# The conditioning products of the front stage are moved into TensorE's pause, and idle stretches are filled with products nobody reads

## The chip, the cores and the metric

One Trainium2 chip, all 8 cores, which lie on two dies of four. Every core runs the same program on its own inputs and the cores don't speak to each other. The metric is the time of the slowest core in microseconds (us). Two runs of the kernel before gave 425.86 and 428.89 us, the median is 427.38 us.

## The reference, cut to what matters

Two transformer layers on x of 4 batches x 512 tokens x 128 features. Each layer is conditioned by a vector c of its batch:

```python
mod = (silu(c) @ wmod).reshape(B, 6, 1, 128)          # wmod: 128 x 768, one per layer
sa, ca, ga, sb, cb, gb = mod[:, 0] ... mod[:, 5]      # ga, gb: absolute value at least 0.25
h = layernorm(x) * (1 + ca) + sa
x = x + ga * attention(h)       # layer 0: path attention, 32 heads of 8; layer 1: softmax attention, 16 heads of 64
h = layernorm(x) * (1 + cb) + sb
x = x + gb * ffn(h)             # blockwise FP4-rounded activations and weights
```

Layer 0's attention needs, ahead of its recurrence over tokens, q, k, v, a sigmoid gate beta, and a direction w: a low-rank product of h (through 32 features), a causal convolution of 3 taps, SiLU, a rotation by cos and sin of a position angle, and a division by the norm over the 8 features of each head. Everything is in fp32.

## The kernel before, in words

Core n holds batch n // 2. The whole of layer 0 is done twice, once on each core of a pair; layer 1 is halved by query tokens. The program is a row of stages (`start`, `sweep`, `path_attention`, `project_out0`, `feed_forward`, `full_attention`, `feed_forward`, `store`). Each stage is one block: every engine has its own hand-written list of instructions, ordered against the others by semaphores alone, and at the end of a block all engines meet, so the next stage starts when the last engine of this one has drained. There is no planner; the order in the source is the order on each engine.

The change touches only `start` (L245 to L521), features on the partitions and 512 tokens on the free axis. Its TensorE list before:

- `modulation(0)` (L355): the 128x384 product of layer 0's first three conditioning vectors, into the PSUM bank `pm`. VectorE needs two of them for h.
- the transposes of h (L384), the low-rank product (L388), then alternately `project` (q, k, beta; banks `q0` and `q1`, L361) and `widen` (four products into `wide0` and `wide1`, L367), whose results VectorE convolves (L496 to L498).
- `values(0)` and `values(1)` (L374), both into the bank `vp`, the second after ScalarE has read the first (`v_read`).
- two transposes that build the `expand` matrices (L405), the sums of squares per head (L411, from ScalarE's squares L464 of VectorE's w), VectorE's reciprocal (L514, L515), and the spreading of the reciprocals (L420) into the four banks `four`, which VectorE multiplies onto `keep_bw` (L521).
- `modulation(1)`, `(2)` and `(3)`: the other conditioning vectors of both layers. All four go to the same bank `pm`, so each waits until ScalarE's `copy_mod` (L430) has read the one before.

`four` is one PSUM tile of four banks, `tp`, `lowp`, `q0`, `q1`. ScalarE works through: copies of hT and low, q, k, beta, the sine table, four SiLUs of the convolutions (L455), two copies of v (L458), `expand` (L461), two squares (L464), and at the end `copy_mod(0)` to `copy_mod(3)` with the two copies of k to `keep_moved` (L471) between them. The vectors of `modulation(1)` to `(3)` are used in later stages only.

The next stage, `sweep`, runs 8 steps over the tokens of a chunk for two groups of heads: VectorE multiplies (L568), TensorE sums over features (L635), VectorE multiplies and subtracts (L577 to L590), GpSimd and TensorE do the keys and logits beside it.

Semaphores in the functions below: `mod_done` counts modulation products, `mod_copied` their copies, `conv_ready` finished convolutions, `q_read` the banks of `project` that ScalarE has read.

A product in fp32 stands as two MATMUL records in the trace, a transpose as one.

Of the kernel before, what the change touches and what calls it, by code (L numbers as in the profile page):

```python
# [29 lines left out]
LAYERS = 2  # L30
# [6 lines left out]
NG = H0 // HG  # L37
# [137 lines left out]
class Names:  # L175
# [11 lines left out]
    def sem(self, name):  # L187
        return self.ctx.enter_context(self.nc.semaphore(f"{self.stage}_{name}"))
# [56 lines left out]
def start(nc, a, keep):  # L245

    with ExitStack() as ctx:
        m = Names(nc, ctx, "start")
        cond, cond_act = m.sb("cond", [P, LAYERS]), m.sb("cond_act", [P, LAYERS])
        cond_wide = m.sb("cond_wide", [P, LAYERS, P])  # L250
        wmod = m.sb("wmod", [P, LAYERS, 6 * D])
# [7 lines left out]
        hT = m.sb("hT", [P, T])  # L259
# [9 lines left out]
        pm, wide0, wide1, vp = (m.ps(n, [P, 512]) for n in ("pm", "wide0", "wide1", "vp"))  # L269
        four = m.ps("four", [P, TT, 512])  # L270
        tp, lowp, q0, q1 = (four[:, k, :] for k in range(TT))
        wide, qb = [wide0, wide1], [q0, q1]
        sem = m.sem
        wmod_in = [sem(f"wmod_in{k}") for k in range(3)]
        cond_in, x_in, ident_in, table_in, proj_in, same_in = (sem(n) for n in (
# [11 lines left out]
        MODS = 3 * D  # L287

        with nc.Block() as block:
# [58 lines left out]
            @block.tensor  # L348
            def _(pe):
                def modulation(k):  # L350
                    layer, half = k // 2, k % 2
                    if k:
                        pe.wait_ge(wmod_in[min(k, 2)], 16)
                        pe.wait_ge(mod_copied, k)
                    nc.tensor.matmul(pm[:, 0:MODS], cond_wide[:, layer, :], wmod[:, layer, half * MODS:(half + 1) * MODS],  # L355
                                     start=True, stop=True).then_inc(mod_done, 1)

                def project(n, j, k):
                    if k >= 2:
                        pe.wait_ge(q_read, k - 1)  # L360
                    nc.tensor.matmul(qb[k % 2][:], w["qkvb"][:, n, j * P:(j + 1) * P], hT[:], start=True, stop=True)\  # L361
                        .then_inc(q_done, 1)

                def widen(n):
                    if n >= 2:
                        pe.wait_ge(conv_ready, n - 1)
                    nc.tensor.matmul(wide[n % 2][:], w["w2T"][:, CONV[n] * P:(CONV[n] + 1) * P], low[:],  # L367
                                     start=True, stop=True).then_inc(wide_done, 1)

                def values(half):  # L370
                    if half:
                        pe.wait_ge(v_read, 1)
                    for t in range(2):
                        ins = nc.tensor.matmul(vp[:, t * 2 * P:(t + 1) * 2 * P], hT[:, (2 * half + t) * P:(2 * half + t + 1) * P],  # L374
                                               w["qkvb"][:, 2, :], start=True, stop=True)
                    ins.then_inc(v_done, 1)

                pe.wait_ge(wmod_in[0], 16)
                pe.wait_ge(wide_ready, 1)
                modulation(0)  # L380
                pe.wait_ge(ident_in, 16)
                pe.wait_ge(h_ready, 1)
                for t in range(TT):
                    ins = nc.tensor.transpose(tp[:, t * P:(t + 1) * P], h[:, t, :], keep["ident"][:])  # L384
                ins.then_inc(hT_done, 1)
                pe.wait_ge(proj_in, 16 * 5)
                pe.wait_ge(hT_ready, 1)
                nc.tensor.matmul(lowp[0:LOWR, :], w["w1T"][:], hT[:], start=True, stop=True).then_inc(low_done, 1)  # L388
                project(0, 0, 0)
                project(0, 1, 1)  # L390
                pe.wait_ge(low_ready, 1)
                widen(0)
                widen(1)
                project(1, 0, 2)
                project(1, 1, 3)
                widen(2)
                project(3, 0, 4)
                project(3, 1, 5)
                widen(3)
                values(0)  # L400
                values(1)
                pe.wait_ge(same_in, 16)
                pe.wait_ge(keep["placed"], NG + 1)
                for g in range(NG):
                    ins = nc.tensor.transpose(tp[:, g * P:(g + 1) * P], quad[:, g, :, :].rearrange("p b h -> p (b h)"), keep["ident"][:])  # L405
                ins.then_inc(expand_done, 1)
                pe.wait_ge(conv_ready, 3)
                pe.wait_ge(sq_ready, NG)
                for b in range(TT):
                    for g in range(NG):  # L410
                        ins = nc.tensor.matmul(wide[0][b * NG * HG:(b + 1) * NG * HG, 0:P], quad[:, g, b, :],  # L411
                                               sq[:, g, b * P:(b + 1) * P], start=(g == 0), stop=(g == NG - 1))
                ins.then_inc(norm_done, 1)
                pe.wait_ge(inverse_ready, 1)
                pe.wait_ge(expand_ready, 1)
                pe.wait_ge(q_read, 3 * NG)
                for g in range(NG):
                    for b in range(TT):
                        rows = slice(b * NG * HG, (b + 1) * NG * HG)
                        ins = nc.tensor.matmul(four[:, b, g * P:(g + 1) * P], expand[rows, g, :], squares[rows, :],  # L420
                                               start=True, stop=True)
                    ins.then_inc(norm_done, 1)
                for k in range(1, 2 * LAYERS):
                    modulation(k)

            @block.scalar
            def _(act):
                def copy_mod(k):
                    act.wait_ge(mod_done, k + 1)
                    nc.scalar.copy(keep["mod"][:, k // 2, k % 2 * 3:k % 2 * 3 + 3, :].rearrange("p a b -> p (a b)"),  # L430
                                   pm[:, 0:MODS]).then_inc(mod_copied, 1)

                act.wait_ge(cond_in, 16)
                nc.scalar.activation(cond_act[:], cond[:], ACT.Silu).then_inc(cond_ready, 1)
                act.wait_ge(hT_done, 1)
                nc.scalar.copy(hT[:], tp[:]).then_inc(hT_ready, 1)
                act.wait_ge(low_done, 1)
                nc.scalar.copy(low[:], lowp[0:LOWR, :]).then_inc(low_ready, 1)
                for g in range(NG):
                    act.wait_ge(q_done, g + 1)  # L440
                    nc.scalar.mul(keep["seen"][g][:, 0:C, :], qb[g][:].rearrange("p (c i) -> p i c", i=C), SCALE0)\
                        .then_inc(q_read, 1)
                for g in range(NG):
                    act.wait_ge(q_done, NG + g + 1)
                    nc.scalar.copy(keep["k"][g][:], by_place(qb[g][:])).then_inc(q_read, 1)
                for g in range(NG):
                    act.wait_ge(q_done, 2 * NG + g + 1)
                    nc.scalar.activation(placed(beta[:, g, :]), by_place(qb[g][:]), ACT.Sigmoid, bias=w["bt_b"][:, g:g + 1])\
                        .then_inc(q_read, 1)
                for k in (1, 0):  # L450
                    act.wait_ge(angles_ready[k], 1)
                    nc.scalar.activation(cos_sin[:, k, :], angle[:, k, :], ACT.Sin).then_inc(tables_ready, 1)
                for n in range(4):
                    act.wait_ge(conv_ready, n + 1)
                    nc.scalar.activation(cv[:, CONV[n], :], cv[:, CONV[n], :], ACT.Silu).then_inc(silu_ready, 1)  # L455
                for half in range(2):
                    act.wait_ge(v_done, half + 1)
                    nc.scalar.copy(keep["v"][:, 2 * half:2 * half + 2, :, :].rearrange("p t g f -> p (t g f)"), vp[:])\  # L458
                        .then_inc(v_read, 1)
                act.wait_ge(expand_done, 1)  # L460
                nc.scalar.copy(expand[:].rearrange("p g f -> p (g f)"), tp[:, 0:NG * P]).then_inc(expand_ready, 1)  # L461
                for g in range(NG):
                    act.wait_ge(w_raw, g + 1)
                    nc.scalar.activation(sq[:, g, :], keep["w"][g][:].rearrange("p i c -> p (i c)"), ACT.Square).then_inc(sq_ready, 1)  # L464
                act.wait_ge(h_ready, 1)
                act.wait_ge(q_read, 2 * NG)
                for k in range(2 * LAYERS):
                    copy_mod(k)
                    if k < NG:

                        nc.scalar.copy(keep["moved"][k][:], keep["k"][k][:])  # L471

            @block.vector
            def _(vec):
# [1038 lines left out]
```

## Time and profile before

| | |
|---|---|
| runs shown | 425.86 and 428.89 us, median 427.38 |
| profiled execution, own time | 428.81 us |
| its span, slowest core (core 3) | 427.0 us |
| spans of the 8 cores | 419.1 to 427.0 us |
| busy share in core 3 | TensorE 81%, VectorE 77%, ScalarE 45%, GpSimd 38% |
| mean granted TensorE clock by core | 0.884 (core 3) to 0.911 |
| `start` in core 3 | from the first instruction to 50.16 us |
| `sweep` in core 3 | 50.16 us to about 113 us |

### The profile page before, as it was taken

Reading aid. Unit: us, or ns where it says so; the run is one execution under the profiler, and the core shown is the slowest. Engines: PE = TensorE matmul, PEld = TensorE weight load, DVE = VectorE, ACT = ScalarE, POOL = GpSimd, SP = SyncE. Lnnn points to the kernel's source line nnn. Section 1 sums busy time; section 2 is a strip of 40 time slices with the busy share of each in tenths; the row PEclk is TensorE's granted clock in tenths of the full one; section 3 lists DMA queues with packets and bytes.
Section 4 is the critical chain, followed back from the end, with each engine's and each line's share of the span. In section 5 each row is a group of like instructions: output and inputs, shape, how many; then the busy total and the mean of one; then the engine's idle time right before and its main releaser. Section 6 shows DMA issues by size and latency. Waiting matters only on the chain. (4 is left out here: it accounts for less than half of the span.)

```text
span 427.0 us, 7887 instructions; the slowest of 8 cores (419.1 to 427.0 us)
## 1 busy us (share of the span) xinstructions
PE 347.6 (81%) x2804; PEld 198.8 (47%) x2804; DVE 328.4 (77%) x765; ACT 190.2 (45%) x546; POOL 161.1 (38%) x195
## 2 busy tenths in 40 slices
PE   1684676775699899999999999567779989998775
PEld 0222244442566556655565555333545455555533
DVE  3786299999786988988887788487746767867584
ACT  1175100003277678878886783031103466564121
POOL 6991256672379969675341480010010000000000
PEclk9995599999855899999999999658969999999859
DMA  6920000000000000000000000000000000000000
GB/s 174 283 109 0 3 0 0 0 2 0 0 3 2 2 2 3 2 2 2 2 3 3 2 2 2 0 2 0 2 0 0 0 2 1 2 0 2 0 2 13
DMA packets 3754, 6.69 MB, mean 16 GB/s; under 512 B 1611, under 2 KB 2635, under 8 KB 3499
## 3 DMA queue, kind: packets, MB, share of 16 engines
q1 hardware_dynamic: 3603, 5.92, 4.7%
q0 software_dynamic: 112, 0.26, 0.4%
q8 instruction: 23, 0.38, 0.3%
q14 instruction: 16, 0.13, 0.1%
HBM read 6.05 MB, written 0.13 MB: 14 GB/s over the span
## 5 line engine op out<-in xcount | busy, mean ns | idle before, releaser
L819 PE MATMUL path_s<-keep_z,path_bdq 64*64 64x8 f32 (+62 forms) x504 | 76.6, 421 | 2.3 <-ACT keep_prob L895 2.3
L811 PE MATMUL path_z<-keep_z,path_bdh 64*64 64x8 f32 (+61 forms) x496 | 71.9, 415 | 3.8 <-DVE path_bdq L751 3.8
L746 DVE COPY keep_probT<-path_t 128x128 f32<-128x128 f32 (+3 forms) x128 | 56.4, 482 | 14.7 <-PE path_t L829 14.6
L895 ACT ACTIVATE keep_prob<-path_s,path_nmax 128x8 f32<-128x8 f32 (+42 forms) x128 | 61.0, 479 | 11.9 <-DVE path_nmax L917 10.1
L917 DVE TENSOR_REDUCE path_nmax<-path_s 128x1 f32<-128x8 f32 (+42 forms) x128 | 54.8, 428 | 4.4
L883 ACT COPY keep_z<-path_z 128x8 f32<-128x8 f32 (+61 forms) x124 | 44.2, 370 | 23.4 <-PE path_z L811 20.7
L829 PE MATMUL path_t<-keep_ident,keep_prob 128*128 128x128 f32 x320 | 53.7, 301 | 0.7 <-DVE keep_probT L746 0.7
L829 PEld LDWEIGHTS path_t<-keep_ident,keep_prob 128*128 128x128 f32 x320 | 35.7, 148 | 24.1 <-issue 13.8
L811 PEld LDWEIGHTS path_z<-keep_z,path_bdh 64*64 64x64 f32 x496 | 30.9, 154 | 27.5 <-issue 15.4
L635 PE MATMUL sweep_v<-keep_probT,keep_same 128*128 128x512 f32 (+7 forms) x64 | 28.3, 569 | 18.5 <-DVE keep_probT L568 18.5
L751 POOL TENSOR_TENSOR path_bdh<-keep_seen,keep_same 128x256 f32<-128x256 f32 x31 | 26.7, 862 | 38.7 <-PE path_s L819 29.0
L819 PEld LDWEIGHTS path_s<-keep_z,path_bdq 64*64 64x64 f32 x504 | 30.6, 152 | 4.6 <-ACT keep_prob L895 3.4
L618 POOL TENSOR_TENSOR sweep_kprod<-keep_moved,keep_w 128x64 f32<-128x64 f32 (+6 forms) x14 | 18.9, 1348 | 33.4 <-DVE keep_moved L590 16.8
L1341 POOL COPY att_wide<-att_rinv 128x256 f32<-128x256 f32 x8 | 3.2, 400 | 73.4 <-DVE att_rinv L1377 73.4
L1322 ACT ACTIVATE att_prob<-att_s,att_nmax 128x512 f32<-128x512 f32 x32 | 21.7, 683 | 19.8 <-DVE att_nmax L1373 19.8
L751 POOL TENSOR_TENSOR path_bdq<-keep_seen,keep_same 128x256 f32<-128x256 f32 x31 | 27.1, 875 | 0.0
L605 ACT COPY keep_z<-keep_moved 128x512 f32<-128x512 f32 x4 | 4.1, 1136 | 51.0 <-DVE keep_moved L590 51.0
L895 ACT ACTIVATION_READ_ACCUMULATOR keep_prob<-path_s,path_nmax 128x1 f32 x128 | 25.1, 196 | 0.0
L846 PE MATMUL path_o<-keep_probT,keep_v 128*32 128x128 f32 (+3 forms) x640 | 24.5, 287 | 0.3 <-DVE keep_probT L746 0.3
L635 PEld LDWEIGHTS sweep_v<-keep_probT,keep_same 128*128 128x128 f32 x64 | 11.0, 206 | 26.8 <-DVE keep_probT L568 21.2
L915 DVE COPY path_s<-keep_lg 128x8 f32<-128x8 f32 x128 | 20.6, 161 | 3.2 <-PE path_s L819 2.0
L1373 DVE TENSOR_REDUCE att_nmax<-att_s 128x2 f32<-128x1024 f32 x16 | 19.5, 1221 | 4.3 <-PE att_s L1237 4.2
(238 smaller groups left out, 658.8 us busy)
## 6 DMA issues: line engine op xcount, KB each, us to landing
keep_wqkvT<-in_wqkvT SPq DMA_DIRECT2D x1, 1536.0 KB
keep_wg<-in_wg SPq DMA_DIRECT2D x1, 704.0 KB
start_qkvb<-in_qkvb SPq DMA_DIRECT2D x1, 512.0 KB, 5.8
keep_b_v<-in_b_v SPq DMA_DIRECT2D x1, 512.0 KB
keep_woT<-in_woT SPq DMA_DIRECT2D x1, 512.0 KB
start_wmod<-in_wmod SPq DMA_DIRECT2D x2, 192.0 KB, 6.3
start_wmod<-in_wmod SPq DMA_DIRECT2D x1, 384.0 KB, 7.1
keep_wd<-in_wd SPq DMA_DIRECT2D x1, 352.0 KB
```

Of the source, the lines that this page charges most:

```text
L635: ins = nc.tensor.matmul(ps_v[g][:, lo:c0 + BANK, :].rearrange("p c n -> p (c n)"), keep["same"][:], prod[g][:, lo:c0 + BANK, :].rearrange ...
L746: nc.vector.tensor_copy(probT[r][kb % 2][:, 0:j, i % BCH, :], ps_t[n % 2][:, 0:j * P].rearrange("p (j f) -> p j f", f=P))\
L751: return eng.tensor_tensor(dst[:].rearrange("p c (h d) -> p c h d", d=HD), src[:, :, k * BCH:(k + 1) * BCH].rearrange("p d c -> p c d").un ...
L811: ins = nc.tensor.matmul(ps_z[n % 2][rows, 0:C * i], bdh[r][i // BCH % 2][rows, i % BCH, :], now[rows, :], start=True, stop=True)
L819: ins = nc.tensor.matmul(ps_s[n % 3][rows, 0:C * i], bdq[r][i // BCH % 2][heads, i % BCH, :], now[heads, :], start=True, stop=True)
L829: ins = nc.tensor.transpose(ps_t[n % 2][:, j * P:(j + 1) * P], prob[r][i % BCH][:, j * P:(j + 1) * P], keep["ident"][:])
L846: ins = nc.tensor.matmul(ps_o[q0:q0 + QH * HD, (r * OCH + at) * QH * C:(r * OCH + at + BCH) * QH * C] .rearrange("p (c f) -> p c f", c=BCH ...
L883: nc.scalar.copy(z[r][(i + 1) % 2][:, 0:C * i], ps_z[n % 2][:, 0:C * i]).then_inc(z_copied, 1)
L895: nc.scalar.activation(prob[r][i % BCH][:, 0:size(i)], ps_s[n % 3][:, 0:size(i)], ACT.Exp, bias=nmax[:, col:col + 1], accum_out=rsum[:, co ...
L915: nc.vector.tensor_copy(ps_s[n % 3][:, C * i:size(i)], lg[r][:, C * i:size(i)]).then_inc(own_in, 1)
L917: nc.vector.tensor_reduce(nmax[:, col:col + 1], ps_s[n % 3][:, 0:size(i)], AX_X, ALU.max, negate=True).then_inc(max_done, 1)
L1322: nc.scalar.activation(prob[n % 2][k][:], ps_s[n % 2][:, k, :], ACT.Exp, bias=nmax[:, n, k:k + 1], accum_out=rsum[:, n, k:k + 1]).then_inc ...
```

## The change

It stands in TensorE's and ScalarE's lists of `start` alone.

- Each modulation product gets its own bank: `pm`, `lowp`, `wide1`, `q0`. The wait for the copy of the one before goes.
- `modulation(1)` to `(3)` move from the end of the list to between `values(0)` and `values(1)`. The second waits for the fourth convolution (`wide1` read), the third until all of `project`'s banks are read.
- The wait for the third convolution ahead of the sums of squares goes (the fourth has been waited for earlier), and the wait for `q_read` ahead of the spreading becomes one for the two copies that read `lowp` and `q0`.
- Products whose results are never used are added: one of 384 columns into `q1` after `modulation(0)`; and with `busy(bank)`, the identity with hT, 512 columns: one after `modulation(3)`, one after the `expand` transposes, two at the end into `vp`, after ScalarE has read it the second time.
- ScalarE copies modulations 1 and 3 between its two copies of v, and 0 and 2 after the squares; the two copies to `keep_moved` come last.

```diff
@@ start @@
+        mod_bank = [pm, lowp, wide1, q0]
@@ tensor: modulation(k) @@
                         pe.wait_ge(wmod_in[min(k, 2)], 16)
-                        pe.wait_ge(mod_copied, k)
-                    nc.tensor.matmul(pm[:, 0:MODS], cond_wide[:, layer, :], wmod[...],
+                    nc.tensor.matmul(mod_bank[k][:, 0:MODS], cond_wide[:, layer, :], wmod[...],
+                def busy(bank):
+                    nc.tensor.matmul(bank, keep["ident"][:], hT[:], start=True, stop=True)
                 modulation(0)
+                nc.tensor.matmul(q1[:, 0:MODS], cond_wide[:, 0, :], wmod[:, 0, 0:MODS], start=True, stop=True)
...
                 values(0)
+                modulation(1)
+                pe.wait_ge(conv_ready, 4)
+                modulation(2)
+                pe.wait_ge(q_read, 3 * NG)
+                modulation(3)
+                busy(q1)
                 values(1)
...
                 ins.then_inc(expand_done, 1)
-                pe.wait_ge(conv_ready, 3)
+                busy(q1)
                 pe.wait_ge(sq_ready, NG)
...
                 pe.wait_ge(expand_ready, 1)
-                pe.wait_ge(q_read, 3 * NG)
+                pe.wait_ge(mod_copied, 2)
...
-                for k in range(1, 2 * LAYERS):
-                    modulation(k)
+                pe.wait_ge(v_read, 2)
+                busy(vp[:])
+                busy(vp[:])
@@ scalar @@
-                                   pm[:, 0:MODS]).then_inc(mod_copied, 1)
+                                   mod_bank[k][:, 0:MODS]).then_inc(mod_copied, 1)
...
                         .then_inc(v_read, 1)
+                    if half == 0:
+                        copy_mod(1)
+                        copy_mod(3)
...
-                for k in range(2 * LAYERS):
-                    copy_mod(k)
-                    if k < NG:
-                        nc.scalar.copy(keep["moved"][k][:], keep["k"][k][:])
+                copy_mod(0)
+                copy_mod(2)
+                for g in range(NG):
+                    nc.scalar.copy(keep["moved"][g][:], keep["k"][g][:])
```

## Rows read from the trace of the kernel before

**Rows 1.** The page's head.
```profile
span 427.0 us, 7887 instructions; the slowest of 8 cores (419.1 to 427.0 us)
```

**Rows 2.** Cores: span and mean granted TensorE clock.
```profile
core 0: 419.1 us, clock 0.908
...
core 3: 427.0 us, clock 0.884
core 4: 424.0 us, clock 0.895
```

**Rows 3.** Timeline, TensorE, core 3: start, length, line, output<-inputs, count [idle before <-releaser].
```profile
29.06 1.13 PE L374 MATMUL start_vp<-start_qkvb,start_hT 128*128 128x256 f32 x4
35.29 2.07 PE L374 MATMUL start_vp<-start_qkvb,start_hT 128*128 128x256 f32 x4 [5.10 <-ACT keep_v L458]
...
39.45 1.10 PE L411 MATMUL start_wide<-start_sq,start_quad 128*32 128x128 f32 x16 [1.66 <-ACT start_sq L464]
...
41.97 1.24 PE L420 MATMUL start_four<-start_squares,start_expand 32*128 32x128 f32 x16 [1.41 <-DVE start_squares L515]
...
47.72 1.62 PE L355 MATMUL start_pm<-start_wmod,start_cond_wide 128*128 128x384 f32 x2 [0.66 <-ACT keep_mod L430]
```

**Rows 4.** Timeline, ScalarE, core 3, 34 to 50 us.
```profile
34.68 0.56 ACT L458 COPY keep_v<-start_vp 128x512 f32<-128x512 f32 x1
...
38.15 1.16 ACT L464 ACTIVATE start_sq<-keep_w 128x512 f32<-128x512 f32 x2
...
49.38 0.48 ACT L430 COPY keep_mod<-start_pm 128x384 f32<-128x384 f32 x1 [1.80 <-PE start_pm L355]
```

**Rows 5.** Timeline, VectorE, core 3, 22 to 54 us.
```profile
22.45 0.75 DVE L496 TENSOR_SCALAR start_cv<-start_wide,start_conv 128x512 f32<-128x512 f32 x1 [3.38 <-PE start_wide L367]
...
30.74 0.75 DVE L498 SCALAR_TENSOR_TENSOR start_cv<-start_wide,start_conv,start_cv 128x510 f32<-128x510 f32 x1
...
40.63 0.29 DVE L514 TENSOR_SCALAR start_squares<-start_wide 128x128 f32<-128x128 f32 x1 [0.93 <-PE start_wide L411]
...
43.27 1.29 DVE L521 TENSOR_TENSOR keep_bw<-keep_bw,start_four 128x512 f32<-128x512 f32 x2 [1.36 <-PE start_four L420]
...
50.16 1.72 DVE L568 TENSOR_TENSOR keep_probT<-keep_seen,keep_bw 128x576 f32<-128x576 f32 x2 [5.61 <-PEq L289]
...
53.74 0.76 DVE L577 TENSOR_TENSOR keep_probT<-sweep_v,keep_w 128x576 f32<-128x576 f32 x1 [1.86 <-PE sweep_v L635]
```

**Rows 6.** Stretches, core 3: stretch, length, busy by engine (count), PEclk, DMA, GB/s.
```profile
30.00:32.00 2.00, 0.19 (x1) 0.00 (x0) 1.45 (x2) 1.97 (x4) 1.84 (x4) 0.84 0.00 0
31.00:50.00 19.00, 9.66 (x44) 4.76 (x44) 8.89 (x13) 8.96 (x17) 2.58 (x4) 0.51 0.00 0
80.00:90.00 10.00, 5.68 (x16) 2.60 (x15) 10.00 (x12) 0.00 (x0) 7.13 (x5) 1.00 0.00 0
```

**Rows 7.** Timeline, TensorE, core 3, 8 to 27 us.
```profile
8.56 1.65 PE L355 MATMUL start_pm<-start_wmod,start_cond_wide 128*128 128x384 f32 x2 [8.56 <-DMA start_wmod<-in_wmod]
13.88 1.09 PE L384 MATMUL start_four<-keep_ident,start_h 128*128 128x128 f32 x4 [3.68 <-DVE start_h L241]
...
17.55 3.74 PE L361 MATMUL start_four<-start_hT,start_qkvb 128*128 128x512 f32 x4
...
23.13 1.98 PE L361 MATMUL start_four<-start_hT,start_qkvb 128*128 128x512 f32 x4
```

**Rows 8.** Timeline, TensorE, core 3, first step of the sweep at the upper clock.
```profile
56.22 1.35 PE L635 MATMUL sweep_v<-keep_probT,keep_same 128*128 128x128 f32 x4 [0.23 <-DVE keep_probT L568]
```

**Rows 9.** Stretches, core 3, path attention.
```profile
170.00:230.00 60.00, 60.00 (x802) 34.76 (x799) 51.70 (x146) 48.80 (x147) 31.52 (x39) 1.00 0.01 2
```

**Rows 10.** Stretches at the end, core 3, then core 0.
```profile
350.00:430.00 80.00, 64.12 (x374) 37.01 (x372) 51.87 (x112) 31.42 (x80) 3.79 (x9) 0.90 0.01 3
350.00:430.00 80.00, 53.48 (x334) 31.31 (x330) 47.34 (x106) 28.39 (x73) 3.39 (x8) 0.97 0.01 3
```

**Rows 11.** Timeline, VectorE, core 0: where the sweep starts.
```profile
49.55 1.71 DVE L568 TENSOR_TENSOR keep_probT<-keep_seen,keep_bw 128x576 f32<-128x576 f32 x2 [5.61 <-PEq L289]
```

More of the change, by code:

```diff
@@ L353, in modulation @@
                         pe.wait_ge(wmod_in[min(k, 2)], 16)
-                        pe.wait_ge(mod_copied, k)
-                    nc.tensor.matmul(pm[:, 0:MODS], cond_wide[:, layer, :], wmod[:, layer, half * MODS:(half + 1) * MODS],
+                    nc.tensor.matmul(mod_bank[k][:, 0:MODS], cond_wide[:, layer, :], wmod[:, layer, half * MODS:(half + 1) * MODS],
                                      start=True, stop=True).then_inc(mod_done, 1)
```

## The prediction

> **What bounds the kernel now.** I read the page's head first: a span of 427.0 us in core 3 [rows 1], in an execution of 428.81 us, so 1.81 us lie around the span. That execution stands 1.43 us above the median of the two runs (427.38). Then the cores: 427.0 in core 3, which also has the lowest mean clock, 424.0 in core 4 and 419.1 in core 0 [rows 2]. The cores run the same program, so the slowest one is the one with the least luck with TensorE's clock, which matters below.
>
> The change touches one stage, so its worth is read from that stage's end. VectorE finishes its last product onto keep_bw at 43.27 + 1.29 = 44.56 us. Its next instruction belongs to the sweep, starts at 50.16 and stood idle for 5.61 us, and what released it was TensorE's sequencer, the meeting at the end of the block [rows 5]. TensorE's timeline says what it was doing: when L420 ends at 41.97 + 1.24 = 43.21 the three late conditioning products follow, the last from 47.72 to 49.34, with 0.66 us of waiting for ScalarE's copy ahead of it [rows 3]. ScalarE then copies for 0.48 us, to 49.86 [rows 4], and 0.30 us later the sweep starts. None of these vectors is needed for the sweep. So 5.3 us (44.56 to 49.86) are exposed: a chain of product, copy, product, copy that one bank forces.
>
> The second thing to see is the pause and the clock. TensorE is idle for 5.10 us before values(1) at 35.29 [rows 3]. In 30 to 32 us it works 0.19 of 2 us and the mean clock sinks to 0.84; over 31 to 50 us the mean is 0.51, the lower level, although TensorE works about half of that time again [rows 6]. The same four products of values take 1.13 us at the upper level and 2.07 at the lower [rows 3]. Two projects take 3.74 us at 17.55 and 1.98 us at 23.13 [rows 7]: a 512-column product costs 1.87 or 0.99 us.
>
> **The change, part by part.**
>
> *Three products and their copies leave the end.* Removed behind L420, which ends at 43.21: everything to 49.86. In the pause at the upper clock a 384-column product should take 384/512 x 0.99 = 0.74 us (an estimate; the same product took 1.65 at the lower level [rows 7]). modulation(1) follows values(0) at 30.19 and ends at 30.9. (2) waits for the fourth convolution, which ends at 30.74 + 0.75 = 31.49 [rows 5]. What queues behind that wait is (3), the first busy product and values(1), and values(1) couldn't start before ScalarE's copy ends at 34.68 + 0.56 = 35.24 [rows 4]. (2), (3) and the busy product end near 34.1, so the wait costs nothing. The second busy product follows the expand transposes, about 36.9 to 37.9, in front of L411 at 39.45: nothing.
>
> *ScalarE.* copy_mod(1) and (3) are 2 x 0.48 = 0.96 us from 35.24, to about 36.2. The second copy of v can't start before values(1) ends, at about 36.4. The cover is this wait; without it the squares could come up to 0.96 us later. copy_mod(0) and (2) and two copies to keep_moved, which used to be spread along the tail, now follow the squares (38.15 + 1.16 = 39.31 [rows 4]) and end by about 41.6, ahead of VectorE's 44.56: nothing.
>
> *The dummy product after modulation(0).* 1.65 us from 10.2, inside the 3.68 us idle before the transposes at 13.88 [rows 7]: no cost. Can it gain? At most: if it raised the clock and kept it up through the first two projects, they would shrink from 3.74 to 1.98 and the low-rank product by about 0.9, and VectorE's first convolution, idle for 3.38 us until then [rows 5], could come 2.7 us earlier. I take 0, because about 2 us without a product follow it, and in 30 to 32 us a pause like that brought the clock down; 2.7 stays as an end.
>
> *The sums of squares and the spreading.* L411 is 1.10 us and L420 1.24 us at the lower clock [rows 3]. With the ratio of values (1.13/2.07 = 0.55) they would be 0.60 and 0.68: gains of 0.50 and 0.56, both on the path through VectorE's reciprocal.
>
> *Two closing busy products.* They come behind L420, and the block can't end before them. This is the new end of the stage. Held clock: 43.21 - 0.50 - 0.56 + 1.98 = 44.13, after VectorE's 43.5. Gain at the end: 49.86 - 44.13 = 5.7. Clock lost in the idle stretches around L411, so that L420 and the closing pair run at 1.2 GHz: 43.21 - 0.50 + 3.74 = 46.45, gain 3.4. I take 4.5, between them. For holding: from 30 to 38 us TensorE would be about three quarters busy, and 5.68 of 10 us busy kept 1.00 in 80 to 90 us [rows 6]. Against it: from 37.9 to 41.5 only L411 remains, 0.6 us of work. Yet L420 and the closing pair are then 5 us without a gap, and an unbroken run like this, from 17.55 on, came before the drop of a project from 1.87 to 0.99 us [rows 7]; where the clock falls it may come back before the pair is through.
>
> *The sweep's first step.* VectorE idles 1.86 us there for TensorE at the lower clock [rows 5]; the same kind of step costs TensorE 1.35 us for 640 columns twice at the upper one [rows 8], so about 1.2 for 576, against 1.2/0.55 = 2.2 at the lower. Gain 1.1 with the clock up, 0 without; I take 1.0, since the closing pair fills the time right before it.
>
> Sum: 4.5 + 1.0 = **5.5 us**. Against its own execution 428.81 - 5.5 = 423.3; on the scale of the median 427.38 - 5.5 = **421.9 us**, 1.3% faster. All bounds together give 1.2 (first rival) to 5.7 + 1.1 + 2.7 = 9.5 us.
>
> A rule speaks against added products. The trace shows one pair of levels: in 170 to 230 us TensorE is busy 60.00 of 60 us at 1.00 [rows 9]. The Trainium skill ("TensorE: Matmul & The Clock Gate", Part 1, What's actually happening) says that once three cores of a die run dense products the whole die drops to 13/16 of the clock; by it the closing pair would take 1.98 x 16/13 = 2.44 us (an estimate from the page), and the sum would be 5.0, not 5.5. The trace doesn't agree, since row 9's stretch is the densest of all and shows no such level.
>
> **The rivals.**
>
> *A. The clock stays down all the same.* If it falls at 31 us as before, (2) and (3) take 1.65 each and the busy product 1.87: 31.6 to 36.8. values(1) ends at 38.9 instead of 37.36, the transposes and the second busy product push L411 from 39.45 to about 41.1, and L420 ends at about 44.9; with 3.74 behind it the stage ends at 48.65. Gain 1.2 and nothing in the sweep: 426.2. For it: the mean of 0.51 over 31 to 50 us came with half of the time busy. Against it: the fall came after a pause that is now filled. This is also the case in which the change doesn't do what it says. Chance 0.15, with the cases between it and 3.4.
>
> *B. Slower.* The later stages keep their work, but they start 5.5 us earlier against the clock's changes. Behind the start of the sweep core 3 takes 427.0 - 50.16 = 376.8 us and core 0 419.1 - 49.55 = 369.6 us [rows 2, 11], with equal programs; in 350 to 430 us the mean clock is 0.90 in the one and 0.97 in the other [rows 10]. The place is path attention and the last feed-forward. If one core drew such a loss of 7.3 us a second time beyond core 3's, the time would be 427.4 - 5.5 + 7.3 = 429.2; it decides from 5.5 us on, three quarters of the whole spread seen. Core 3 is already the worst of eight, so 0.06.
>
> *C. The luck parts.* Core 3 is last in this sum also because its front and its rest are both bad. If no core draws core 3's rest, core 4's stands for the slowest: 424.0 + 1.81 - 5.5 = 420.3. With the dummy's gain on top it goes to 417.6. Chance 0.16.
>
> **How the numbers follow.** Forecast 0.63, A 0.15, B 0.06, C 0.16. The two runs before lie 1.5 us either side of their median. The forecast's own range is gains of 3.4 to 6.8: 420.6 to 424.0, with that spread 419.1 to 425.5. Taking in A at the top and most of C below gives **418.6 to 426.2**. A measurement of this kernel tells about 2% (8.5 us, so 418.8) from no change: faster than that needs C with the dummy's gain, or every bound at once, 0.10; slower by it needs B well beyond its price, 0.02; within 0.88.
>
> **What would show it.** The stage's products of L355 at 30.2 to 33.1 and their copies at 35.2 and later; PEclk at 1.00 through 31 to 38 us; VectorE's idle time before L568 down from 5.61 to between 0.9 and 2.5 us; the sweep beginning, in a core with core 3's early clock, between 44.4 and 46.8; the 1.86 us before L577 near 0.8. Rival A shows as values(1) at 2.07 and L411 past 40.5. B and C show only behind the sweep, as rest times outside 370 to 377. The prediction is wrong if L411 comes later although the clock is up, if anything but the closing pair ends the stage, or if the sweep's clock falls again after its start.

## The result and the profile after

The changed kernel takes 0.9885 of the time before, with a 95% interval of 0.9852 to 0.9918: 1.15%, or 4.9 us of 426.0. Every ratio and mean in this text leaves out the runs in which a whole die ran slower; they are six of the eleven of the changed kernel and one of the ten before, so the plain medians (426.82 after, 426.01 before) don't show the gain. The five that are left of the changed kernel lie between 420.22 and 421.95 us. A second comparison, in the last set of experiments, gave 0.9842 (0.9804 to 0.9880), with means of 427.0 and 420.6 us, 6.4 us apart; expected were 0.985 to 0.992. Forecast were 5.5 us, which lies between the two.

The profiled execution took 421.60 us. Its page begins:

```profile
span 419.8 us, 7905 instructions; the slowest of 8 cores (415.9 to 419.8 us)
```

The slowest is now core 6. Its early clock was like core 3's before (its first project starts at 17.66 us, there at 17.55 [rows 7]), so the two timelines can be laid side by side. TensorE, core 6 of the changed kernel (start, length, line, output<-inputs, count, idle time before):

```profile
28.90 1.13 PE L374 MATMUL start_vp<-start_qkvb,start_hT 128*128 128x256 f32 x4
29.87 0.81 PE L355 MATMUL start_four<-start_wmod,start_cond_wide 128*128 128x384 f32 x2
31.38 0.91 PE L355 MATMUL start_wide<-start_wmod,start_cond_wide 128*128 128x384 f32 x2 [0.71 <-DVE start_cv L514]
32.13 0.81 PE L355 MATMUL start_four<-start_wmod,start_cond_wide 128*128 128x384 f32 x2
32.78 1.02 PE L381 MATMUL start_four<-start_hT,keep_ident 128*128 128x512 f32 x2
35.13 1.13 PE L374 MATMUL start_vp<-start_qkvb,start_hT 128*128 128x256 f32 x4 [1.33 <-ACT keep_v L471]
...
36.32 1.02 PE L381 MATMUL start_four<-start_hT,keep_ident 128*128 128x512 f32 x2
39.05 0.67 PE L423 MATMUL start_wide<-start_sq,start_quad 128*32 128x128 f32 x16 [1.71 <-ACT start_sq L480]
41.15 1.24 PE L432 MATMUL start_four<-start_squares,start_expand 32*128 32x128 f32 x16 [1.43 <-DVE start_squares L531]
42.32 3.09 PE L381 MATMUL start_vp<-start_hT,keep_ident 128*128 128x512 f32 x4
```

The three late products stand in the pause, between 29.87 and 32.94, and values(1) takes 1.13 us where it took 2.07 [rows 3]. The sums of squares (L423, was L411) went from 1.10 to 0.67 us. The spreading product (L432, was L420) still takes 1.24: the clock was lost again ahead of it. The closing pair ends at 45.41 (42.32 + 3.09). VectorE of the same core:

```profile
39.82 0.29 DVE L530 TENSOR_SCALAR start_squares<-start_wide 128x128 f32<-128x128 f32 x1 [0.27 <-PE start_wide L423]
...
42.45 1.28 DVE L537 TENSOR_TENSOR keep_bw<-keep_bw,start_four 128x512 f32<-128x512 f32 x2 [1.36 <-PE start_four L432]
45.70 1.71 DVE L584 TENSOR_TENSOR keep_probT<-keep_seen,keep_bw 128x576 f32<-128x576 f32 x2 [1.97 <-PEq L290]
48.13 0.76 DVE L593 TENSOR_TENSOR keep_probT<-sweep_v,keep_w 128x576 f32<-128x576 f32 x1 [0.71 <-PE sweep_v L651]
```

The idle time ahead of the sweep fell from 5.61 to 1.97 us, and the sweep starts at 45.70 instead of 50.16, 4.46 us earlier. The wait in its first step fell from 1.86 to 0.71 us [rows 5]. The stretches of core 6 (stretch, length, busy by engine with counts, PEclk, DMA share, GB/s):

```profile
31.00:38.00 7.00, 4.63 (x14) 2.29 (x14) 4.66 (x7) 6.20 (x12) 2.61 (x4) 1.00 0.00 0
38.00:41.00 3.00, 0.67 (x16) 0.40 (x16) 2.69 (x5) 2.41 (x5) 0.00 (x0) 1.00 0.00 0
41.00:46.00 5.00, 4.26 (x20) 2.12 (x20) 1.68 (x4) 0.00 (x0) 0.31 (x2) 0.66 0.01 2
```

The clock held from 31 to 41 us (a mean of 0.51 from 31 on before [rows 6]), fell after a stretch with 0.67 us of work in 3, and came back within the closing pair.

One core is one draw. The table gives means over the eight cores of the profiled executions: from the start of each stage to the meeting at its end, read from the semaphore events there; in the last column the mean core span over all runs counted (for the kernel before, those of the first set of experiments). In the single runs of the changed kernel it lies between 416.6 and 417.9 us. "Step 1 late" counts cores in which VectorE's wait in the sweep's first step was 1.4 us or more, that is, TensorE at the lower clock.

| kernel | front stage | sweep | step 1 late | mean core span |
|---|---|---|---|---|
| before | 48.2 | 63.3 | 8 of 8 | 422.0 |
| changed | 44.1 | 62.9 | 3 of 8 | 417.4 |
| changed, again | 44.2 | 63.5 | 6 of 8 | 417.4 |

The sweep of the second profile lies above the 62.5 to 63.2 us that were expected of it: how many cores start the sweep late changes from one execution to the next.

### The profile page after: what moved, and what is told of

Read it like the earlier page. It is cut to its first block and busy times, and to the rows that moved or that the text cites. A ratio compares the mean times of both kernels' runs of the same rounds, so it can differ in the third digit from the quotient of the medians.

```text
span 419.8 us, 7905 instructions; the slowest of 8 cores (415.9 to 419.8 us)
## 1 busy us (share of the span) xinstructions
PE 344.3 (82%) x2814; PEld 196.7 (47%) x2814; DVE 326.3 (78%) x765; ACT 189.2 (45%) x546; POOL 161.4 (38%) x195
## 5 line engine op out<-in xcount | busy, mean ns | idle before, releaser
L827 PE MATMUL path_z<-keep_z,path_bdh 64*64 64x8 f32 (+61 forms) x496 | 70.2, 406 | 3.8 <-DVE path_bdq L767 3.8
L911 ACT ACTIVATE keep_prob<-path_s,path_nmax 128x8 f32<-128x8 f32 (+42 forms) x128 | 61.0, 479 | 12.7 <-DVE path_nmax L933 10.7
L845 PE MATMUL path_t<-keep_ident,keep_prob 128*128 128x128 f32 x320 | 52.1, 295 | 0.7 <-DVE keep_probT L762 0.7
L651 PE MATMUL sweep_v<-keep_probT,keep_same 128*128 128x512 f32 (+7 forms) x64 | 27.4, 553 | 18.8 <-DVE keep_probT L584 18.8
L827 PEld LDWEIGHTS path_z<-keep_z,path_bdh 64*64 64x64 f32 x496 | 29.8, 149 | 26.7 <-issue 15.0
L835 PEld LDWEIGHTS path_s<-keep_z,path_bdq 64*64 64x64 f32 x504 | 29.3, 147 | 5.2 <-ACT keep_prob L911 4.0
```

The costliest lines, as they stand in the source:

```text
L651: ins = nc.tensor.matmul(ps_v[g][:, lo:c0 + BANK, :].rearrange("p c n -> p (c n)"), keep["same"][:], prod[g][:, lo:c0 + BANK, :].rearrange ...
L827: ins = nc.tensor.matmul(ps_z[n % 2][rows, 0:C * i], bdh[r][i // BCH % 2][rows, i % BCH, :], now[rows, :], start=True, stop=True)
L835: ins = nc.tensor.matmul(ps_s[n % 3][rows, 0:C * i], bdq[r][i // BCH % 2][heads, i % BCH, :], now[heads, :], start=True, stop=True)
L845: ins = nc.tensor.transpose(ps_t[n % 2][:, j * P:(j + 1) * P], prob[r][i % BCH][:, j * P:(j + 1) * P], keep["ident"][:])
L911: nc.scalar.activation(prob[r][i % BCH][:, 0:size(i)], ps_s[n % 3][:, 0:size(i)], ACT.Exp, bias=nmax[:, col:col + 1], accum_out=rsum[:, co ...
```

## The experiments

All times of experiments are ratios to the kernel before on the same chip. Two theories were set against each other: that the gain is the exposed tail of products and copies (theory 1), or that it is TensorE's clock, held by the unread products (theory 2).

**Moving alone.**

```diff
-                nc.tensor.matmul(q1[:, 0:MODS], ...)      # the dummy after modulation(0)
-                busy(q1)      # twice
-                pe.wait_ge(v_read, 2)
-                busy(vp[:])
-                busy(vp[:])
```

> The changed kernel without any of its five unread products; the moved modulation products, their own banks and ScalarE's new order stay. Theory 1 (the gain is the exposed tail of products and copies): the stage now ends with VectorE, 0.3 us behind its last product at about 44.6 us, some 0.5 us or more earlier than in the changed kernel; the clock is low in the sweep's first step (idle 1.9 us there, not 0.7). Both cancel: ratio to before 0.985 to 0.990. Theory 2 (the gain is TensorE's clock, held by the unread products): most of the gain goes, ratio 0.995 to 1.00, with the clock low from the pause until well into the sweep.

Measured: 0.9907 (0.9890 to 0.9924), front stage 42.6, sweep 63.6, mean core span 417.5 us. VectorE of core 0:

```profile
41.75 1.29 DVE L531 TENSOR_TENSOR keep_bw<-keep_bw,start_four 128x512 f32<-128x512 f32 x2 [1.36 <-PE start_four L429]
43.36 1.72 DVE L578 TENSOR_TENSOR keep_probT<-keep_seen,keep_bw 128x576 f32<-128x576 f32 x2 [0.32 <-PEq L290]
46.94 0.76 DVE L587 TENSOR_TENSOR keep_probT<-sweep_v,keep_w 128x576 f32<-128x576 f32 x1 [1.86 <-PE sweep_v L645]
```

The stage is 1.5 us shorter than in the changed kernel, since VectorE ends it (0.32 us of idle time, the meeting alone), and the sweep starts late in all eight cores (1.86 us again). The two cancel: 417.5 against 417.4 us of mean span, the same within the scatter. The ratio lies just above theory 1's range (0.985 to 0.990), its interval reaches into it, and the whole interval is below theory 2's 0.995. The five unread products, where the change puts them, earn nothing on the mean that these runs could tell; theory 2, as the cause of the gain, falls.

**Without the closing pair.**

```diff
-                pe.wait_ge(v_read, 2)
-                busy(vp[:])
-                busy(vp[:])
```

> The changed kernel without the two closing products into vp and their wait. Theory 1: the stage ends 0.3 us behind VectorE's last product instead of behind TensorE: VectorE's idle time ahead of the sweep falls from 1.9 to 2.7 us to about 0.9 us, so the front stage is 1.0 to 1.8 us shorter than 44.1 us on the mean of cores; the sweep's first step may lose up to 1.1 us in more cores than three. Ratio 0.985 to 0.989. Theory 2: without the closing pair the sweep starts at the lower clock in all cores, its mean length rises from 62.9 to 64 us or more, and the ratio is above 0.990.

Measured: 0.9896 (0.9861 to 0.9931), front stage 42.2, sweep 64.4, mean span 416.8 us. The stage is 1.9 us shorter than the changed kernel's, a little more than expected, and the sweep 1.5 us longer, as theory 2 said of it, with its first step late in all eight cores. The ratio lies between the two forecasts (up to 0.989, above 0.990). The pair is paid at the front and pays back in the sweep. By the profiles it costs 0.4 us more than it returns; the mean spans (416.8 and 417.4) differ by 0.6 us, which is not clear of their scatter.

**Banks alone.** The late products stay at the end, each in a bank that is free there.

```diff
+        mod_bank = [pm, wide1, vp, wide0]
-                        pe.wait_ge(mod_copied, k)
+                pe.wait_ge(conv_ready, 4)
+                pe.wait_ge(v_read, 2)
                 for k in range(1, 2 * LAYERS):
                     modulation(k)
```

> The kernel before, with its modulation products still at the end of the list, but each in a bank of its own that is free there (pm, wide1, vp, wide0), so that none waits for a copy; no unread product. What moving adds to the banks alone is read from it. Theory 1: the three products run back to back at the lower clock (about 1.6 us each, one copy of 0.48 behind the last): the stage ends near 48.7 instead of 49.9 us in core time of before, 1.3 us less; as they are an unbroken run they may raise the clock for the sweep's first step, up to 1.1 more. Ratio 0.994 to 0.998. Theory 2: ratio 0.990 to 0.994, since an unbroken run ahead of the sweep is all the clock wants.

Measured: 0.9987 (0.9956 to 1.0017), above both ranges; the interval reaches into theory 1's and excludes theory 2's. One of its eight runs, 429.02 us with cores 4 and 5 at granted clocks of 0.864 and 0.874, lies 3.6 us above all the others; without it the ratio of the means is 0.9974, inside theory 1's range. On the mean of the cores there is more: front stage 46.0 (2.2 us less), sweep 62.8, mean span 419.2 us against 422.0. The first step is late in only four of eight cores, with no unread product in the kernel: three modulation products in a row at the end of the stage do what the closing pair does, and about as often. In its core 3 VectorE's idle time before the sweep is 3.60 us where it was 5.61 [rows 5]; the three products take 1.65 and twice 1.49 us without a gap. Why the slowest core kept nearly all of its time while the mean lost 2.8 us is open. The profile shows only where: three cores with a late first step take 375.4 to 375.5 us from the sweep's start to the end, the four with an early one 369.4 to 371.3 us, and most of the difference lies behind the sweep (311.8 us against 306.9 to 308.9).

**Without the dummy.**

```diff
-                nc.tensor.matmul(q1[:, 0:MODS], cond_wide[:, 0, :], wmod[:, 0, 0:MODS], start=True, stop=True)
```

> The changed kernel without the 384-column unread product after modulation(0). In the changed kernel four cores of eight had the clock up at 10.5 to 12.7 us and down again 3.4 us later, and up for good at 17.3 to 19.5; before, no core had it up ahead of 17.5. Theory 1 (it is in the pause and gives nothing): front stage within 0.3 us of 44.1 us on the mean of cores, ratio 0.985 to 0.990. Rival: it brings the clock up earlier for the low-rank product and the first projects in some cores, the front stage gets 0.5 to 1.0 us longer without it and the ratio rises to 0.990 to 0.992.

Measured: 0.9896 (0.9879 to 0.9913), front stage 44.3, sweep 62.5 with a late first step in one core, mean span 417.2 us. No cost and no gain that can be told, as theory 1 said, although the dummy does something. TensorE in core 1 of the changed kernel:

```profile
8.37 1.49 PE L386 MATMUL start_four<-start_wmod,start_cond_wide 128*128 128x384 f32 x2
11.83 0.63 PE L390 MATMUL start_four<-keep_ident,start_h 128*128 128x128 f32 x4 [1.97 <-DVE start_h L241]
13.23 1.25 PE L394 MATMUL start_four<-start_hT,start_w1T 128*32 128x512 f32 x2 [0.77 <-ACT start_hT L449]
14.40 3.40 PE L361 MATMUL start_four<-start_hT,start_qkvb 128*128 128x512 f32 x4
```

The transposes take 0.63 us where they took 1.09, so the clock was up, and the two projects behind them take 3.40 us, close to the 3.74 of the lower level [rows 7]: it was gone again. That the dummy raises it is borne out by counting: the clock falls ahead of 20 us, so it had been up, in 25 of the 80 cores of the ten profiles with the dummy and in none of the 32 cores of the four without.

**The pauses filled.** If the clock is lost in the two idle stretches around the sums of squares (1.71 and 1.43 us above), filling them should keep it.

```diff
                 ins.then_inc(expand_done, 1)
                 busy(q1)
+                busy(q1)
...
                 ins.then_inc(norm_done, 1)
+                busy(q1)
                 pe.wait_ge(inverse_ready, 1)
```

> The changed kernel with two more unread products of 512 columns into q1, where TensorE still pauses: a second one ahead of the wait for the squares (pause of 1.71 us) and one behind the sums of squares, while VectorE takes the reciprocal (pause of 1.43 us). Theory 1 (the clock is lost in these two pauses, and with it the spreading product's 0.56 us and 1.1 to 1.8 us of the closing pair): the clock stays up through the front stage in nearly all cores, the stage goes from 44.1 to 42.3 to 43.0 us on the mean of cores, the sweep's first step stays short; ratio to before 0.982 to 0.987. Rival: in some cores the products run at the lower clock (1.87 us each) and delay the sums or the spreading by up to 0.4 us; the stage stays at 44 us and the ratio at 0.988 to 0.992.

Measured: 0.9845 (0.9737 to 0.9954), front stage 42.1, sweep 61.6, mean span 413.7 us (the kernel before has 421.5 in this set). The granted clock doesn't fall between 31 and 81 us in any core, and the sweep's first step is early in all eight. The same with one closing product instead of two:

> As the kernel with both pauses filled, but one closing product instead of two. With the clock up TensorE then ends before VectorE, so the closing product is free. Theory 1: stage mean 42.0 to 42.6 us, 0.3 to 0.6 us less than with two; the sweep's first step at the upper clock in most cores; ratio 0.981 to 0.987. Rival: the sweep starts with a pause of 1.4 us and more, the clock falls in more cores, the sweep's mean goes from 62.9 towards 64 us and takes the gain back; ratio 0.987 to 0.990.

Measured: 0.9827 (0.9734 to 0.9920), front stage 41.8, sweep 62.1, mean span 413.4 us; the first step late in two cores of eight. Both intervals are wide, with two runs counted in each, so this one was run again:

> The kernel with both pauses filled and one closing product once more, on the chip that the others of this call run on: stage mean 41.6 to 42.2 us, sweep mean 61.5 to 62.5 us, ratio 0.980 to 0.985, and 0.4% or more below the changed kernel's own in this call. Rival: its earlier 0.9827 was the scatter of few runs, and it comes out level with the changed kernel, 0.986 to 0.990.

Measured: 0.9805 (0.9762 to 0.9849), front stage 41.6, sweep 62.4, mean span 414.1 us, with the changed kernel at 0.9842 beside it; the first step is late in one core. The ratios are 0.4% apart (419.0 and 420.6 us), with intervals that overlap, so on the slowest core the gain isn't clear of the noise. The mean span is 3.3 us less (five runs of each, 413.3 to 414.8 against 417.1 to 417.7), and that is clear. TensorE in core 3 of this second run:

```profile
34.73 1.88 PE L381 MATMUL start_four<-start_hT,keep_ident 128*128 128x512 f32 x4
37.77 0.67 PE L424 MATMUL start_wide<-start_sq,start_quad 128*32 128x128 f32 x16 [1.16 <-ACT start_sq L481]
38.37 1.12 PE L381 MATMUL start_four<-start_hT,keep_ident 128*128 128x512 f32 x2
39.86 0.73 PE L434 MATMUL start_four<-start_squares,start_expand 32*128 32x128 f32 x16 [0.37 <-DVE start_squares L532]
40.52 1.12 PE L381 MATMUL start_vp<-start_hT,keep_ident 128*128 128x512 f32 x2
```

and VectorE there:

```profile
42.27 1.72 DVE L585 TENSOR_TENSOR keep_probT<-keep_seen,keep_bw 128x576 f32<-128x576 f32 x2 [0.32 <-PEq L290]
44.69 0.76 DVE L594 TENSOR_TENSOR keep_probT<-sweep_v,keep_w 128x576 f32<-128x576 f32 x1 [0.71 <-PE sweep_v L652]
```

The spreading product takes 0.73 instead of 1.24 us, the closing product ends before VectorE does, the stage ends with VectorE (0.32), and the sweep still starts at the upper clock (0.71): both halves at once, which the changed kernel has only one at a time. Is the closing product needed then?

```diff
-                pe.wait_ge(v_read, 2)
-                busy(vp[:])
```

> Both pauses filled and no closing product: are the closing products needed once the pauses are filled? If the clock is kept by the pauses' filling, the stage stays at 41.8 us (VectorE ends it), the sweep at 62 us, ratio 0.981 to 0.985, level with one closing product. If the pause of about 2.5 us between the spreading product and the sweep's first sums lets the clock fall, the low clock appears at 41 to 45 us in most cores, the sweep's mean is 63.5 us or more and the ratio 0.985 to 0.989.

Measured: 0.9845 (0.9784 to 0.9907), front stage 41.6, sweep 63.8, mean span 415.4 us. The clock falls between 41.2 and 44.4 us and the first step is late in all eight cores (1.68 to 1.87 us), as the second case said. One closing product is worth 1.3 us of mean span.

**The closing products doubled.**

```diff
                 busy(vp[:])
                 busy(vp[:])
+                busy(vp[:])
+                busy(vp[:])
```

> The changed kernel with four closing products instead of two: the suspected cost doubled. Theory 1 (the closing products end the stage and each is paid in full, the sweep gains nothing more from them): the stage gets 2.0 us (upper clock) to 3.7 us (lower) longer on the mean of cores, 46.1 to 47.8 us; the sweep mean stays at 62.3 to 62.9 us; ratio 0.993 to 0.998. Rival (the closing products buy the sweep's clock, and the pair is too short in some cores): the sweep mean falls by 0.6 us or more, to 62.3 us or below, and the ratio stays under 0.993.

Only one run counts (424.08 us, against 425.08 to 428.60 before), so there is no ratio. The profile can be read: the front stage is 45.9 us, 1.8 us longer, a little under the range, the first step early in all eight cores, and the sweep 62.5 us, 0.4 less than the changed kernel's. The cost is about that of theory 1. The pair was too short in some cores, as the rival said, but in this one profile what four buy is a fifth of what they cost.

**The end of the sweep.** With the first step early a sweep of the changed kernel takes 62.3 to 62.5 us, late 63.6 to 63.9. Of the 1.3 us the mean of the changed kernel shows 0.4. In its core 6, TensorE and then VectorE in the last step:

```profile
94.10 1.98 PE L651 MATMUL sweep_v<-keep_probT,keep_same 128*128 128x512 f32 x4 [1.88 <-DVE keep_probT L584]
99.51 3.50 PE L651 MATMUL sweep_v<-keep_probT,keep_same 128*128 128x512 f32 x4 [3.43 <-DVE keep_probT L584]
```

```profile
103.05 1.23 DVE L593 TENSOR_TENSOR keep_probT<-sweep_v,keep_w 128x1024 f32<-128x1024 f32 x1 [1.20 <-PE sweep_v L651]
```

After 3.43 us without work the last sums run at the lower clock, and VectorE waits. The experiment fills these pauses:

```diff
                 for s in range(C):
                     for g in range(NG):
+                        if s == C - 1:
+                            pe.wait_ge(kpart_ready[0], C - 1)
+                            fill(3 if g else 1)      # identity by 512 columns of wqkvT, into ps_k[0]
                         dots(s, g)
```

> The changed kernel with four unread products of 512 columns in the sweep's last step (one ahead of the first group's sums, three between the two groups' sums), where TensorE pauses for 1.88 and 3.43 us. It asks where the sweep's gain of 1.1 us in its first step went: the sweep's mean fell only from 63.3 to 62.9 us. Theory 1 (given back at its end, where the clock falls in all eight cores 97 to 101 us into the span and the last sums and 32 logit products run at 1.2 GHz): the fall goes, the last step is up to 1.8 us shorter, sweep mean 61.0 to 61.8 us, ratio 0.982 to 0.986. Rival (it is VectorE that bounds the end of the sweep, or the unread products push the last sums back): sweep mean 62.5 us or more, ratio 0.987 to 0.992.

Measured: 0.9858 (0.9825 to 0.9891), sweep mean 61.6, mean span 414.7 us. TensorE in core 4 of this kernel:

```profile
96.01 2.74 PE L676 MATMUL sweep_k<-keep_wqkvT,keep_ident 128*128 128x512 f32 x6
99.61 1.98 PE L651 MATMUL sweep_v<-keep_probT,keep_same 128*128 128x512 f32 x4 [0.86 <-DVE keep_probT L584]
```

The last sums take 1.98 us. The sweep takes 60.8 us with an early first step and 62.0 to 62.2 with a late one: 1.6 us less than the changed kernel in either case. The front stage is the changed kernel's, and the first step is late in five cores of eight here. But this loss is not new: in core 6 of the kernel before the clock also fell there (at 104.5 us), and the same sums took 2.82 us. So theory 1 was right on what the fill would bring and wrong on where the first step's gain had gone. It wasn't given back at the end of the sweep; it was missing in three cores, and two cores of the kernel before had been spared the late fall (sweeps of 62.0 us). The kernel with both pauses filled and two closing products shows the same without a fill in the sweep: in four of its cores the clock falls at 81 to 83 us instead of 95 to 99, and their sweep takes 60.8 us.

**Both together.** Both pauses of the front stage filled, one closing product, and the four products in the sweep.

> Both pauses of the front stage filled, one closing product, and the four unread products in the sweep's last step. If the two gains are of different stages and add up: stage mean 41.8 us as with the pauses filled, sweep mean 60.8 to 61.3 us, ratio to before 0.976 to 0.982. If they share one cause (a clock kept up in front only moves the next fall): sweep mean 62 us, ratio 0.983 to 0.986.

Measured: 0.9780 (0.9728 to 0.9832), front stage 41.7, sweep 60.9, mean span 413.1 us. The fastest and the slowest core of its profile:

```profile
core 4: 417.3 us, clock 0.918
core 5: 409.0 us, clock 0.943
```

The stages add up as expected: 48.2 + 63.3 = 111.5 us before, 107.0 changed, 102.6 here. It has the lowest ratio of all versions, though its interval overlaps with the changed kernel's: the mean of its runs is 418.2 us, where the changed kernel had 420.6 and the kernel before 427.0 in the same set.

## Why the prediction was right, and where it was off

The ratio's 4.9 us (6.4 in the second comparison) and the 4.6 us of mean core span (422.0 to 417.4) stand against 5.5 forecast. That the time itself came so near, 421.2 us on the mean where 421.9 was forecast, is in part luck: the base of 427.38 was the median of two runs that ten runs put at 426.0, and these 1.4 us too much were offset in part by the 0.6 us too much in the gain.

- **The exposed tail** was the right place. The sweep starts 4.46 us earlier in the core with the like early clock, 0.16 of which it had gained before values(0), and the front stage is 4.1 and 4.0 us shorter on the mean of the cores; forecast 4.5.
- **Three products and copies in the pause at no cost:** right. An estimate of 0.74 us each, 0.81 to 0.91 as the timeline shows them. Core 6's list stands 0.16 us earlier than core 3's of before at values(0) (28.90 and 29.06) and still at values(1) (35.13 and 35.29), so nothing was pushed back. ScalarE's two copies fit into its wait for values(1), of which 0.46 us were left.
- **The fall around the sums of squares:** right. The clock fell in all eight cores, at 37.8 to 41.2 us. The sums of squares gained 0.43 us (forecast 0.50), the spreading nothing in seven cores and 0.44 in one, and the closing pair took 3.00 to 3.78 us, inside the bounds of 1.98 and 3.74 but for 0.04.
- **values(1) at the upper clock** was put at nothing. It is 0.94 us shorter (2.07 to 1.13), and ScalarE's second copy of v starts 1.10 us earlier (36.30 and 37.40). Little of it reaches the sums of squares, because ScalarE's second square now waits for VectorE's w, by 0.68 to 1.44 us in all eight cores, where core 3 before had no such wait. From values(0) to the sums of squares core 6 takes 10.15 us and core 3 before took 10.39: the term is worth 0.24 us. ScalarE in core 6:

```profile
38.37 0.63 ACT L480 ACTIVATE start_sq<-keep_w 128x512 f32<-128x512 f32 x1 [0.68 <-DVE keep_w L522]
```

- **The sweep's first step** was the mis-sized term. Where the clock was up it gave 1.15 us (1.86 to 0.71), as forecast (1.1). I took 1.0 for all cores "since the closing pair fills the time right before it". The clock was back for the first step in 5 cores of 8 in one profile, in 2 of 8 in the other and in 3 of 8 with the sweep's end filled, whose front stage is the same; the mean sweep of the changed kernel changed by -0.4 and +0.2 us.
- **The dummy** at 0, with 2.7 us as the end: right in its sum. It did raise the clock ahead of the transposes in four cores (in one of the second profile), which I hadn't expected; without it the stage differs by 0.2 us.
- **Rival A** didn't come: no core of the changed kernel lost the clock at 31 us. Its fall is possible, though: in core 7 of the kernel with everything filled the clock was down from 31.9 to 35.3 us, and values(1) took 2.08 us there. **Rival B** neither: the time behind the sweep's start is 372.8 us on the mean before and 372.9 after, though over the cores it narrowed from 369.6 to 376.8 to 371.1 to 374.1. **Rival C**'s condition came, its time didn't: no core of the profile drew core 3's rest, and yet the slowest core's time lies as far above the mean span after (421.2 and 417.4) as before (425.8 and 422.0), 3.8 us. The prediction also named as a sign of being wrong a clock that falls again after the sweep's start. Taken by its words this came in all eight cores, first at 98 to 101 us, as it does in the kernel before at 88 to 106 us; it didn't tell the two apart.
- **The rule on 13/16.** The rule of the Trainium skill ("TensorE: Matmul & The Clock Gate", Part 1, Seeing it yourself, where it stands) would have made the sum 5.0. No profile of any kernel here shows a level other than the two; that the measured 4.9 is near 5.0 comes from the sweep's term. The closing pair took 3.00 to 3.78 us, where the rule gave 2.44. The prediction's own argument against the rule is weaker than it says: row 9's stretch is the densest by busy time, but many of its products use only a 64x64 part of the array.

What I missed beyond the sum is that the change pays for its unread products: moving the three products alone brings the same mean span.

## What to carry to other kernels

Work that only later stages need belongs in an engine's pause with a bank of its own, and that part of the gain can be read off the timeline before. Products nobody reads helped here only where they stood in an idle stretch and reached up to the work that is to run fast: a closing pair that ends the stage cost about as much as it brought, and two more products in the pauses before it, with one at the end instead of two, brought 3 us of mean span more (1.6 us on the slowest core, which is not clear of the scatter). With a clock that falls at different moments in each core, read means over the cores beside the time of the slowest; one profile's slowest core showed 1.15 us in the first step, and the mean of two profiles next to nothing.

## What the runs showed of the hardware

The same sweep, with equal work, takes about 60.8, 62.3, 63.8 or 65.0 us by where the clock is down in it (60.8 in the kernel with both pauses filled, 62.3 and 63.8 in the changed kernel, 65.0 in the one with the moving alone); being down in the first step accounts for 1.3 us of that and in the last for 1.6. A rise gained early need not last: in four cores of the changed kernel the dummy brought the clock up at 10.5 to 12.7 us, and it was down again 3.4 us later, behind a pause of about 2 us and four transposes.
